# Storing graph-attention exponentials as packed f16 pairs, masked after the turn

### Which function is being tuned?

```python
def reference(x, adj, beta, weight):          # x 4096x128 f32, adj 4096x4096 f32 of 0 and 1
    n = norm(x, axis=1, keepdims=True)
    cos = beta[0] * (x @ x.T) / (n @ n.T + 1e-07)
    Pm = softmax(cos + (1.0 - adj) * -1e9, axis=1)
    x1 = layernorm(x + Pm @ x)
    return layernorm(x1 + adj @ (x1 @ weight))
```

### Which lines change?

A pair's exponential is split before it is masked. ScalarE writes the high f16 part and VectorE the low f16 part into the two halves of one 32-bit word of W (ring of five; E keeps three), and VectorE takes the minimum of the word and the mask byte times 2^110, both as f32: a mask of 0 gives the word 0, a mask of 1 leaves it. Kept pairs store the unmasked words; a turned pair is eight transposes of words, and one VectorE minimum straight from PSUM into W. Rows i are put in another order (the even ones of a block, then the odd ones) by the cast that writes the mask to DRAM, and all column orders follow it, so that the transposes read contiguous columns. TensorE weighs four pairs behind instead of three. The per-block arithmetic (sums, residual, moments) starts at a step that depends on the block's first turned pair.

```diff
-    LAG = 3
-    RING = 4
+    LAG = 4
+    RING = 5
+    ES = 3
...
+    def sums_at(b):
+        first = [m for m in range(NP) if turned(b, m)][0]
+        return max(LAG, min(8, first + 3))
...
-        E = sb("E", [P, RING, 2, BI], F32)
-        eh = sb("eh", [P, RING, 2, BI], F16)
-        el = sb("el", [P, RING, 2, BI], F16)
+        E = sb("E", [P, ES, 2, BI], F32)
+        W = sb("W", [P, RING, 2, BI], F32)
...
+        def at(t):
+            return slice((t % 2 * 2 + t // 2) * P, (t % 2 * 2 + t // 2 + 1) * P)
+        def words(b, m):
+            return kept_rows(b, m // 2)[:, m % 2, :, :] if kept(b, m) else W[:, (b * NP + m) % RING, :, :]
+        def parts(b, m):
+            return words(b, m).bitcast(F16).rearrange("p a (i h) -> p h a i", h=2)
+        def weigh_cols(part, n, a, t):
+            return W[:, n % RING, a, at(t)].bitcast(F16).rearrange("p (i h) -> p h i", h=2)[:, part, :]
...
-                pool.dma_start(piece(adj8_v, b, c), piece(adj_v, b, c)).then_inc(piece_cast[c], 16)
+                pool.dma_start(piece(adj8_w, b, c), piece(adj_v, b, c)).then_inc(piece_cast[c], 16)
...
             def exp_pair(b, m):
-                if turned(b, m):
-                    act.wait_ge(lo_done, n - RING + 1)
-                    nc.scalar.activation(E[:, m % RING, :, :], S[m % 2], ACT.Copy, scale=EPRE).then_inc(e_done, 1)
-                    return
...
+                nc.scalar.activation(E[:, ne % ES, :, :], S[m % 2], ACT.Exp,
+                                     bias=col(C_BB), scale=col(C_BS)).then_inc(e_done, 1)
             def split_hi(b, m):
-                act.wait_ge(masked, n + 1)
...
-                nc.scalar.activation(eh[:, m % RING, :, :], E[:, m % RING, :, :], ACT.Copy,
-                                     scale=ECAST).then_inc(hi_done, 1)
+                nc.scalar.activation(parts(b, m)[:, 1, :, :], E[:, ne % ES, :, :], ACT.Copy, scale=ESC).then_inc(hi_done, 1)
...
-                    exp_pair(b, m)
-                    split_hi(*((b, m - 1) if m else (b - 1, NP - 1)))
+                    if not turned(b, m):
+                        exp_pair(b, m)
+                        split_hi(b, m)
...
             def mask_pair(b, m):
-                    nc.vector.tensor_tensor(turned_view(e), turned_view(e), turned_mask(b, m),
-                                            ALU.min).then_inc(masked, 1)
...
-                    nc.vector.scalar_tensor_tensor(out=e, in0=unmasked(b, m), scalar=EPRE, in1=mask_bytes(b, m),
-                                                   op0=ALU.mult, op1=ALU.min).then_inc(masked, 1)
+                if turned(b, m):
+                    dve.wait_ge(s_filled, n + 1)
+                    words_in = S[m % 2]
+                else:
+                    dve.wait_ge(lo_done, computed[n] + 1)
+                    words_in = words(b, m)
...
+                nc.vector.scalar_tensor_tensor(out=W[:, n % RING, :, :], in0=mask_bytes(b, m), scalar=MSC, in1=words_in,
+                                               op0=ALU.mult, op1=ALU.min).then_inc(turned_masked if turned(b, m) else masked, 1)
...
+            def low_and_mask(n):
+                now = n < NPAIR and not computed_pair(n)
+                if now:
+                    if computed_pair(n - 1) and computed_pair(n - 2):
+                        mask_pair(*divmod(n - 2, NP))
+                    mask_pair(*divmod(n, NP))
+                if n <= NPAIR and computed_pair(n - 1):
+                    split_lo(*divmod(n - 1, NP))
+                if computed_pair(n - 2) and not (now and computed_pair(n - 1)):
+                    mask_pair(*divmod(n - 2, NP))
...
             def scores(b, m):
-                    pe.wait_ge(e_done, n - 1)
+                    if turned(*divmod(n - 2, NP)):
+                        pe.wait_ge(turned_masked, n - 1 - computed[n - 1])
+                    else:
+                        pe.wait_ge(e_done, computed[n - 2] + 1)
                 if turned(b, m):
...
-                                start = m % 2 * HB + a
-                                part = (2 * r + a) * P
-                                last = nc.tensor.transpose(S[m % 2][:, u, part:part + P],
-                                                           rows[:, u, r, start:start + HB - a:2], ident[:, :])
+                                last = nc.tensor.transpose(S[m % 2][:, a, at(2 * u + r)],
+                                                           rows[:, u, r, at(m % 2 * 2 + a)], ident[:, :])
...
-                    if m == LAG + 1:
+                    ahead = not turned(b, LAG - 1)
+                    if m == LAG + ahead:
                         weigh(b * NP, read=b)
```

More of the change, by code:

```diff
@@ L53, in resnorm_graph_kernel @@
     SSC = 2.0 ** -11
-    assert D == P and NP % RING == 0
+    assert D == P
     KEPT = {(0, 1): (4, 0), (1, 2): (4, 0), (0, 2): (4, 1), (0, 3): (5, 0), (1, 3): (5, 1), (1, 4): (6, 0), (2, 4): (6, 1),
@@ L143, in kept_rows, with adj_cols @@
             return rows.bitcast(F32).rearrange("p (u a i) -> p u a i", u=2, a=2)
[L145 to L154, removed]
-            if turned(b, m):
[L156 to L161, removed]
+        def at(t):
[6 more added lines that the diff above has]
+            return W[:, n % RING, a, at(t)].bitcast(F16).rearrange("p (i h) -> p h i", h=2)[:, part, :]
+        def adj_cols(r, j, half=None):
+            cols = adjT[:, r, j // 2, :].bitcast(F8).rearrange("p (i a) -> p a i", a=2)[:, j % 2, :]
+            return cols if half is None else cols.rearrange("p (a g q) -> p g a q", a=2, g=2)[:, half, :, :]
         C_G0, C_G1, C_GW, C_PX, C_XS, C_XI, C_B, C_BS, C_BB, C_T2, C_WI, C_WS, C_WU = range(13)
@@ L262, in piece @@
             start = FIRST[-1][1] * 2 * P if (b, c) == (1, 0) else c * PW
-            return v[b, :, start:(c + 1) * PW]
+            return v[(b, Ellipsis, slice(start, (c + 1) * PW))]
         def first_piece(v, f):
             c, n = FIRST[f]
-            return v[c // NP, :, c % NP * 2 * P:(c % NP + n) * 2 * P]
+            return v[(c // NP, Ellipsis, slice(c % NP * 2 * P, (c % NP + n) * 2 * P))]
         def rows_in_twos(t):
@@ L313, in uT_out @@
         def uT_out(part, g):
-            return uT[:, part, g * 512:(g + 1) * 512].rearrange("q (c p a) -> q c a p", c=2, a=2)
+            return uT[:, part, g * 512:(g + 1) * 512]
         def uT_in(g):
-            return psum[:, u_bank(g), :].rearrange("q (c a p) -> q c a p", c=2, a=2)
+            return psum[:, u_bank(g), :]
         ext_rows = psum[:, 7, 0:3 * P].rearrange("q (k p) -> q k p", p=P)
@@ L368, in _ @@
                 if b + 1 < NB:
-                    load_mask(b + 1, range(MP // 2))
+                    load_mask(b + 1)
                 if b >= XB:
                     load_xres(b)
-                if b + 1 < NB:
-                    load_mask(b + 1, range(MP // 2, MP))
                 store_x1(b - 1)
@@ L525, in exp_pair, with split_hi @@
                 n = b * NP + m
+                ne = computed[n]
                 act.wait_ge(s_filled, n + 1)
-                if turned(b, m):
-                    act.wait_ge(lo_done, n - RING + 1)
-                    nc.scalar.activation(E[:, m % RING, :, :], S[m % 2], ACT.Copy, scale=EPRE).then_inc(e_done, 1)
-                    return
-                act.wait_ge(scaled, (computed[n] + 1) * small + 1)
+                act.wait_ge(scaled, (ne + 1) * small + 1)
+                if ne >= ES:
+                    act.wait_ge(lo_done, ne - ES + 1)
+                nc.scalar.activation(E[:, ne % ES, :, :], S[m % 2], ACT.Exp,
+                                     bias=col(C_BB), scale=col(C_BS)).then_inc(e_done, 1)
+            def split_hi(b, m):
+                n = b * NP + m
+                ne = computed[n]
+                act.wait_ge(e_done, ne + 1)
                 if kept(b, m):
@@ L536, in exp_pair @@
                         act.wait_ge(uT_filled, UG)
-                    if slot in AGAIN:
-                        act.wait_ge(masked, (slot + 1) * NP)
+                    if slot in AGAIN and slot < b:
+                        act.wait_ge(masked, computed[(slot + 1) * NP])
+                        if slot:
+                            act.wait_ge(turned_masked, (slot + 1) * NP - computed[(slot + 1) * NP])
                     for done in sorted(pairs_turned(slot, half, b))[-1:]:
                         act.wait_ge(s_filled, done)
[L541 to L548, removed]
-                act.wait_ge(masked, n + 1)
-                if later(b) or m >= RING:
+                elif n >= RING:
                     act.wait_ge(pv_done, n - RING + 1)
-                nc.scalar.activation(eh[:, m % RING, :, :], E[:, m % RING, :, :], ACT.Copy,
-                                     scale=ECAST).then_inc(hi_done, 1)
+                nc.scalar.activation(parts(b, m)[:, 1, :, :], E[:, ne % ES, :, :], ACT.Copy, scale=ESC).then_inc(hi_done, 1)
             def xaug_hi(c):
@@ L607, in _ @@
                         read_out(b - 1)
```

(123 more changed lines are left out.)

42 lines of the change are left out of this document (18 added, 24 removed).

### What did one profiled run look like?

How to read it: one execution, slowest core, us unless ns; L and a number is a source line. 1 busy time by engine, 2 the same in 40 slices (tenths; PEclk the granted TensorE clock), 3 DMA queues, 4 the chain that set the end, 5 groups by cost and what they waited for, 6 DMA issues and landing times.

```text
span 474.8 us, 9013 instructions
## 1 busy us (share of the span) xinstructions
PE 460.4 (97%) x3623; PEld 321.2 (68%) x3623; DVE 380.4 (80%) x600; ACT 316.0 (67%) x375; POOL 60.7 (13%) x75
## 2 busy tenths in 40 slices
PE   7889999999999999999999999999999999999995
PEld 7556776687679667966786778668864444444484
DVE  4899999999999999999999999999973033321363
ACT  5989988898799899979979898998952000000000
POOL 5811010210210120111102002000100000000011
PEclk9999999999999999999999999999999999999999
DMA  8999999999999999999999997950053819931102
GB/s 201 96 108 122 117 115 105 99 124 121 143 135 98 154 144 95 164 112 104 161 107 129 136 128 116 97 124 23 2 187 93 165 39 204 170 76 46 44 23 67
DMA packets 126508, 53.36 MB, mean 112 GB/s; under 512 B 94336, under 2 KB 123904, under 8 KB 126464
## 3 DMA queue, kind: packets, MB, share of 16 engines
q0 software_dynamic: 20064, 16.78, 43.3%
q1 hardware_dynamic: 106112, 35.92, 39.2%
q10 hardware_dynamic: 288, 0.07, 0.1%
HBM read 73.99 MB, written 22.81 MB: 204 GB/s over the span
## 4 chain that ended last, share of the span: by engine, by line
PE 63%; DVE 14%; DMA 14%; issue 3%; POOL 3%; ACT 1%; POOLq 0%; SPq 0%; DVEq 0%; ACTq 0%
PE psum L1148 23%; PE psum L1086 14%; DMA adj_bytes<-in_adj 7%; PE psum L1090 7%; DVE el L800 7%; DMA adjT<-adj_bytes 5%; PE psum L1066 5%; PE psum L1064 5%; PE psum L1065 5%; DVE E L789 3%; PE psum L1054 3%; DVE E L792 2%; POOL rn L448 2%; POOL adjT L454 1%; ACT E L543 1%
## 5 line engine op out<-in xcount | busy, mean ns | idle before, releaser
L1086 PE MATMUL psum<-xaug,eh 128*128 128x257 f16 x1024 | 185.0, 274 | 3.8 <-DVE uT L665 1.6
L1090 PE MATMUL psum<-xaug,el 128*128 128x129 f16 x1024 | 175.7, 221 | 0.0
L800 DVE SCALAR_TENSOR_TENSOR el<-E,eh 128x1024 f16<-128x1024 f32 x128 | 155.6, 1216 | 0.0
L552 ACT ACTIVATE eh<-E 128x1024 f16<-128x1024 f32 x128 | 134.9, 1054 | 11.0 <-DVE E L789 6.0
L1086 PEld LDWEIGHTS psum<-xaug,eh 128*128 128x128 f16 x1024 | 99.5, 98 | 31.7 <-DVE el L800 10.7
L1148 PE MATMUL psum<-adjT,uT 128*128 128x512 fp8e4 (+1 forms) x576 | 112.3, 355 | 0.4 <-DMA uT<-x_parts 0.4
L1090 PEld LDWEIGHTS psum<-xaug,el 128*128 128x128 f16 x1024 | 100.4, 98 | 8.8
L1148 PEld LDWEIGHTS psum<-adjT,uT 128*128 128x128 f16 x576 | 56.0, 98 | 53.3 <-issue 0.6
L543 ACT ACTIVATE E<-psum,sc 128x1024 f32<-128x1024 f32 x56 | 67.5, 1205 | 12.6 <-PE psum L1066 12.2
L792 DVE SCALAR_TENSOR_TENSOR E<-E,adjT 128x1024 f32<-128x1024 f32 x56 | 68.3, 1220 | 3.3 <-ACT E L543 3.1
L1064 PE MATMUL psum<-uT 128*128 128x512 f16 x184 | 69.8, 379 | 0.0
(11 more groups left out here) (89 smaller groups left out, 300.4 us busy)
## 6 DMA issues: line engine op xcount, KB each, us to landing
adj_bytes<-in_adj POOLq DMA_DIRECT2D x27, 512.0 KB, 11.6
adj_bytes<-in_adj POOLq DMA_DIRECT2D x9, 256.0 KB, 7.1
x_rows<-x SPq DMA_DIRECT2D x8, 256.0 KB, 2.8
E<-x_rows SPq DMA_DIRECT2D x8, 256.0 KB, 3.1
out<-E SPq DMA_DIRECT2D x16, 128.0 KB, 2.2
x_parts<-x1p SPq DMA_DIRECT2D x7, 256.0 KB, 4.3
adjT<-in_x SPq DMA_DIRECT2D x3, 512.0 KB, 6.8
uT<-x_parts SPq DMA_DIRECT2D x2, 512.0 KB, 5.8
```

Source lines behind the costliest of these rows:

```text
L552: nc.scalar.activation(eh[:, m % RING, :, :], E[:, m % RING, :, :], ACT.Copy, scale=ECAST).then_inc(hi_done, 1)
L800: nc.vector.scalar_tensor_tensor(out=el[:, s, :, :], in0=E[:, s, :, :], scalar=ECAST, in1=eh[:, s, :, :], op0=ALU.mult, op1=ALU.subtract). ...
L1086: return nc.tensor.matmul(O[t][:, 0:XC], weigh_cols(eh, b, m, a, t), xaug[:, j, :], start=start, stop=stop)
L1090: return nc.tensor.matmul(O[t][:, 0:D + 1], weigh_cols(el, b, m, a, t), xaug[:, j, 0:D + 1], start=False, stop=False)
```

### How long did it take before?

| | |
|---|---|
| time, median of 3 | 477.42 us (475.84 to 479.45) |
| profiled execution | 476.56 us, its span 474.8 us |
| granted clock of TensorE | 0.999 |
| TensorE (PE) busy | 460.4 us, 97% |
| VectorE (DVE) busy | 380.4 us, 80% |
| ScalarE (ACT) busy | 316.0 us, 67% |

### What happened to the run time?

New time over old: 1.0063, so slower.

The changed kernel takes 480.25 us (480.02 to 480.80, 13 runs) against 476.62 us of the kernel before: ratio 1.0063, interval 1.0043 to 1.0082. It is 0.6% slower. The profiled execution has a span of 478.5 us, granted clock 0.995.

What follows compares the result with a forecast made beforehand. The prediction took TensorE to bound the kernel where the change acts. From 477.4 us it took 3 for stalls and 4 for transposes and added 1 for block 0: 471.4 us, range 466 to 477 us.

Steps and rivals of the forecast that it cites:

- TensorE bounds the stage, and freed ScalarE and VectorE time lies under it.: From 142.10 to 340.20 us TensorE lost only some 3.7 us; about 44 us of freed VectorE work lies almost all underneath.
- Computed pairs keep two passes on each engine and TensorE's instructions, so their 2.63 us stands.: In computed pairs: ScalarE, VectorE and TensorE work unchanged, so each pair still recurs after 2.63 us.
- The 3.7 us of stalls, of which I take 3 us: Between 142.10 and 340.20 us TensorE lost some 3.7 us to VectorE; 3 us of it was to come back.
- Transposes of contiguous words gain 4 us.: In 36 turned pairs, eight transposes take 0.88 us instead of 1.01: 4.7 us estimated, 4 us taken.
- The first block loses 1 us, as its first weighing comes later.: Block 0 has no turned pair; its first weighing comes a pair later and behind the mask: 1 us lost.
- The sum.: Whole kernel: 477.4 - 3 - 4 + 1 = 471.4 us.
- The rival, slower casts of the mask.: First blocks wait for masks as reordered casts run slower; with the longer dependence about 484 us; chance of slower 0.07.
- A longer dependence between split, mask and weighing: Part of the slower side: together with slower mask casts it would give about 484 us; chance of slower 0.07.

### Why was the prediction wrong?

The forecast was 471.4 us (466 to 477), faster by more than 1%; measured were 480.25 us, 0.6% slower. The main cause is the stores: ScalarE and VectorE write each of the two f16 parts into every second f16 place, which made ScalarE's split of a pair 0.33 us longer and VectorE's 0.14 us. With these stores made contiguous and every instruction and wait kept (the words then hold meaningless values), the kernel took 470.3 us, 9.9 us less, and 1.6% less than the kernel before (interval 0.9% to 2.2%). With ScalarE's stores alone contiguous it took 473.1 us, with VectorE's alone 477.6 us. By "waiting" I mean below what TensorE's scoring stage takes beyond the undisturbed steps of its instructions.

- **TensorE bounds the stage, and freed ScalarE and VectorE time lies under it.** True of the kernel before (8.9 us of waiting in 340 us) and of the kernel with contiguous stores (7.0 us in 334), where TensorE has 89% of the chain that ended last. In the changed kernel it has 49%, and 16.9 us of waiting in 344.
- **"Computed pairs keep two passes on each engine and TensorE's instructions, so their 2.63 us stands." This step failed.** It counted passes and elements and let each pass keep its price, though the diff writes both splits' results into every second f16 place. ScalarE's split rose from 1.05 to 1.38 us on average (127.1 us over 92), VectorE's from 1.22 to 1.35 (124.4 us over 92). TensorE's own step in an undisturbed computed pair is still 2.63 us. What went is the room under it. Back to back, an exponential and a split step on every 2.46 us on ScalarE (220.49 to 222.95), where contiguous stores give 2.18 (214.27 to 216.45):

The changed kernel's ScalarE, from its timeline:

```profile
220.49 1.18 ACT L536 ACTIVATE E<-psum,sc 128x1024 f32<-128x1024 f32 x1
221.70 1.41 ACT L556 ACTIVATE adjT<-E 128x1024 f16<-128x1024 f32 x1
222.95 1.20 ACT L536 ACTIVATE E<-psum,sc 128x1024 f32<-128x1024 f32 x1
```

The same with contiguous stores:

```profile
214.27 1.19 ACT L536 ACTIVATE E<-psum,sc 128x1024 f32<-128x1024 f32 x1
215.49 1.06 ACT L556 ACTIVATE adjT<-E 128x1024 f16<-128x1024 f32 x1
216.45 1.19 ACT L536 ACTIVATE E<-psum,sc 128x1024 f32<-128x1024 f32 x1
```

  Over the ten computed pairs of a block that leaves ScalarE 1.7 us of room against 4.5 us. Its other work in a block (reading the sums O 1.1 us, four row normalisations 1.7, a split of x1 0.6, by the busy times of their groups) is 3.4 us, more than the first and less than the second; some of it falls among the turned pairs, where ScalarE has nothing else to do, so this says how tight it is and no more. VectorE loses room too: its split and mask, back to back, step on every 2.45 us (141.66 to 144.11), where contiguous stores give 2.27 (137.00 to 139.27). Before the turned pairs of block 3 both engines run without a pause from 139 us on in the changed kernel and still come late, and VectorE frees the turned pair's bank late. This path from the longer splits to TensorE is argued from these rows; that the stores are the cause is shown by the runs.
- **"The 3.7 us of stalls, of which I take 3 us" back.** The sign was wrong: waiting rose by 8.0 us, from 8.9 to 16.9. Up to the last scores of block 0 it went from 4.1 to 5.4 us, and behind them, where these 3 us were to come from, from 4.8 to 11.5. With contiguous stores it was 1.9 us behind them, so there 2.9 us did come back.
- **Transposes of contiguous words gain 4 us.** The mechanism was right, and on TensorE the size too: eight take 0.88 us after 1.0, and reading every second word again in the changed kernel brought their group from 38.1 back to 42.5 us. But in the time this was worth only 1.6 us (480.25 to 481.87), as the waits took the rest.
- **The first block loses 1 us, as its first weighing comes later.** The size came out with contiguous stores, where waiting up to the last scores of block 0 is 5.1 us and was 4.1 before, but by luck: 1.6 of the 5.1 us is a stretch at a low granted clock (0.56 to 0.58 between 26 and 30 us), and without it 3.5 us is left. In the changed kernel it is 5.4 us, of which 1.3 is the clock.
- **The sum.** With contiguous stores its terms come out as 476.6 - 2.9 - 4.5 + 1.0 = 470.2 us, and 470.3 was measured. What the forecast of 471.4 us left out is the price of the strided stores, 9.9 us.
- **The rival, slower casts of the mask.** It named the right side for the wrong reason: a 512 KB cast took 10.8 us to land in the changed kernel and 11.6 us in the kernel before, and TensorE's waits in the blocks were for VectorE and ScalarE. A longer dependence between split, mask and weighing, also named there, does not cost by itself: it is all in the kernel with contiguous stores.

The order in which VectorE takes its passes at a change from computed to turned pairs, which I also suspected, is not a cause: with the turned pair's minimum one place earlier the kernel took 480.0 us with strided stores, and 469.8 after 470.3 us with contiguous ones.

The Trainium skill, "ScalarE: Activation LUTs", section "What ACT_TABLE_LOAD costs", puts an ACTIVATE with immediate scale and bias at 186 ns and 0.833 ns per element, the same for fp32 and bf16; for 1024 elements that is 1.04 us, an estimate. The contiguous split agrees (1.054 us before, 1.057 with contiguous stores), the strided one does not (1.37 to 1.41 us), and there the measurement decides.

### What carries over to other kernels?

Packing two 2-byte values into one word saves passes later and can make each pass that fills the word pay for a store with gaps (here 0.33 and 0.14 us); price that store before counting the passes saved. A split or cast that lies free under TensorE may have only tenths of a microsecond of room per step (0.45 us here, of which the stores took 0.28), and a store that eats this room shows, as far as these traces tell, not in the step itself but where the engine has to catch up: at the next change of work. When a change moves both a price and an order, change the price alone first: here the price alone gave back 9.9 us and the order 0.3.

### What did the runs show of the hardware that was not expected?

- A ScalarE copy of 128x1024 f32 to f16 in SBUF took 1.05 us with contiguous output and 1.37 to 1.41 us with every second f16. VectorE's two-input operation went from 1.22 to 1.32 us where it wrote the kept words and 1.37 where it wrote W. With VectorE's stores alone made contiguous, while it still read the high parts with gaps, it took 1.22 us, so for VectorE it is the write that costs and not the read. The Trainium skill, "SBUF — State Buffer", in the note on cachelines of the section "Door 1: The DMA port swizzle", calls strides free up to 8 bf16, as several accesses then hit one 16-byte line; a stride of two f16, values of the same size, was not free in a write here.
- The weight load of a 128x128 f32 transpose depends on its stride, that of an f16 matmul did not: 98 ns in the mean both in the kernel before, which reads contiguous f16 for its turned pairs, and in the changed one, which reads every second f16 throughout. For f32, every second word before (L1054) and contiguous words after (L1075), minimum, median and maximum in ns:

```profile
L1054 PEld LDWEIGHTS psum<-ident,adjT x288: 194/209/220, 58.8 to 340.8; 128*128 128x128 f32 x144
```

```profile
L1075 PEld LDWEIGHTS psum<-ident,adjT x288: 137/141/144, 59.2 to 343.3; 128*128 128x128 f32 x144
```

- TensorE's granted clock fell to 0.57 from 26 to 30 us in the changed kernel, between its levels of 2.4 and 1.2 GHz in the mean, after TensorE had waited 2.9 us for ScalarE; in the kernel before, with a wait of 1.6 us at that place, it stayed at 1.00. In the run with VectorE's stores contiguous it also stayed at 1.00 there although TensorE had been idle for as long (2.90 us), and with all stores contiguous it fell after 2.7 us, so the length of the wait alone does not decide it. The fall cost the changed kernel 1.3 us of TensorE's time; what brings it on is open.
